# Two-layer graph kernel: clamp, pack and evacuation two halves ahead, a pair's sums stored in three parts

## Chip, cores and metric

One core of one Trainium2 chip. The metric is the device time of one execution in microseconds. The three runs of the kernel before gave 1452.05, 1454.83 and 1456.51, so the median is 1454.83.

## The reference

```
# layer 0: h = relu(layernorm(x));  x = x + ((adj == 1) @ h + h)
# layer 1: h = relu(layernorm(x));  wh = h @ W
#          e[i, j] = leaky_relu(wh[i] . a_src + wh[j] . a_dst, slope 0.01)
#          out = softmax over j of (e where adj > 0, else -1e9) @ wh;  x = x + out + bias
```

x is 8192 x 64 in float32, adj 8192 x 8192 in int32 (256 MB) and sparse: symmetric, with the diagonal set and about one entry in a thousand. Both layers use the same adj.

## The kernel before

**Layer 0** reads adj once. A *row block* is 128 rows, and a *half* is half of its columns, 128 x 4096. A *turn* is four row blocks, eight halves r = 0 to 7; 16 turns make the layer. Each turn is sixteen quarter loads of 1 MB, numbered 0 to 15 in the text, two for each half, that go to four slots (`adj_in`, L385). For each half:

- VectorE (DVE) clamps the two quarters to 0..2 as fp8 (`clamp`, L446, two instructions). That frees the quarters' slots: SyncE's queue (SP) waits at L384 for the clamp of the quarter four back, and then loads into that slot.
- TensorE (PE) packs: 32 small products with powers of two put eight entries of a column into one number in PSUM (`pack`, L626; banks 0 and 1 by turns).
- ScalarE (ACT) takes them to SBUF as 16-bit words (`evacuate`, L770; four places).
- DVE unpacks the words to a mask (`unpack`, four L458), and after each second half keeps one bit of each entry in `words`, for layer 1 (`keep`, L467 and L469).
- PE multiplies the mask with h, which is held in three bf16 parts (`multiply`, 32 products L640); ACT copies the sum out after each second half (`copy_sum`, L779), GpSimd (POOL) adds it to x (`add_sum`, L956 to L959).

Each engine has its own order, written by hand as a body for one turn, with a loop over r. In iteration r, all of them do the clamp, pack and evacuation of half r + 1 (of the next turn's half 0 in iteration 7), and then unpack and multiply half r. Beside that stands, at fixed r, the previous turn's work: the layer norm of four row blocks (`centre` r = 1, `scale` r = 2), the transpose of h (`turn_h` on PE at r = 3, `copy_turned` on ACT at r = 3, L794), the projection (r = 4), `take_wh` (r = 5), and POOL's `base` and `build`, which builds the factors `gparts` of layer 1.

**Pairs.** In turns 5 to 12 (T0 = 5, NE = 8) a part of layer 1 is done early, for the first 16 column blocks of superblock turn - 5. A superblock (four row blocks) has two pairs j = 0, 1 of two row blocks. SP loads s for both (L380) at the start of its body, ahead of the turn's first quarter load, and before that waits until the previous turn's signs are done (`pair_signs`, L378). ACT takes signs, 16 instructions L818 for each pair: j = 0 in iterations 0 and 1, j = 1 in 2 and 3. DVE spreads the kept bits (8 x L317) in iterations 0 and 4 and splits them by sign (L569, L571) in 2 and 5. PE multiplies (L682) in iterations 3 and 4, then 6 and 7, into banks 2 and 3. ACT copies the sums out (`copy_pair`, L827: 4 x 3 x 65 numbers a row, the three being the bf16 parts) in iterations 4 and 7. POOL adds the three parts (`add_pair`, L983 and L987, the second waiting for the store before), and ACT stores the sum (`store_pair`, L832, 128 rows of 1040 bytes) in iteration 7 and in the next turn's iteration 1. Behind turn 12, `between` waits: DVE for the last products, ACT for the last add, which it then stores, and POOL for the stores.

**Layer 1** goes by superblock, in chunks of 16 column blocks: DVE spreads and splits (L317, L341, L344), ACT takes signs (L309), PE multiplies (L360), and `finish` on DVE adds the parts, adds the stored partial sums (L1156; SP loads them at L1052), normalises, and adds to x1 and the bias, which POOL has put together (L1300).

The queues of all engines work in order: a wait holds up all that stands behind it, DMA issues too.

```
                        sp.wait_ge(pair_signs, done(sup * 2 + j))
                    for n, (sup, j) in enumerate(pairs):
                        sp.dma_start(pair_s[:, n, :], s_pairs[sup, j].broadcast_to([P, 2 * P])
                                     ).then_inc(pair_s_in, 16)
                    for m in range(4 * NB):
                        sp.wait_ge(clamped, done(turn * (4 * NB) + m + 1 - 4))
                        sp.dma_start(adj_in[:, m % 4, :],
```

## Time and profile before

| | |
|---|---|
| median of three runs | 1454.83 us |
| the profiled execution | 1459.2 us |
| its span, first to last instruction | 1457.4 us |
| PE busy | 1259.6 us (86%) |
| DVE busy | 1156.1 us (79%) |
| ACT busy | 857.6 us (59%) |
| POOL busy | 365.8 us (25%) |
| read from HBM | 283.20 MB |
| mean granted clock of PE | 0.95 |

Layer 0 ends near 804 us of the span and layer 1 takes the rest, with an overlap at the seam. The page's slices are of 36.4 us each. An engine's idle time counts only where it sets the end of a stage, so the waits of layer 0 are to be read turn by turn.

### The profile page before, as it was taken

How to read it: one execution, taken by the hardware profiler on the slowest of the kernel's cores; microseconds unless marked ns; L12 is line 12 of the kernel's file. 1: busy time of each engine (PE TensorE's matmuls, PEld its weight loads, DVE VectorE, ACT ScalarE, POOL GpSimd, SP SyncE). 2: the span in 40 equal slices, each digit the busy share in tenths (PEclk: the TensorE clock that was granted, in tenths of full speed). 3: DMA queues.
4: the chain of work that ended last, by engine and by line, in shares of the span. 5: the costliest groups of instructions: out<-in, count | busy, mean ns of one | idle time of the engine just before them, and what ended most of it. 6: DMA issues, size and time to landing. Idle time of an engine off the chain costs nothing. (4 is left out here: it accounts for less than half of the span.)

```text
span 1457.4 us, 43332 instructions
## 1 busy us (share of the span) xinstructions
PE 1259.6 (86%) x16613; PEld 1213.5 (83%) x16613; DVE 1156.1 (79%) x2248; ACT 857.6 (59%) x1519; POOL 365.8 (25%) x486
## 2 busy tenths in 40 slices
PE   0677887798889889886887799999999999999997
PEld 0676777688778788886777789999999998999997
DVE  7888888889899998997788667787887766676664
ACT  3222222444553544452222789999899999898992
POOL 3224423325525453554234320000000000000000
PEclk9889999899999899998898899999999999999999
DMA  7799999998899899898999010000100000000000
GB/s 251 299 388 396 403 386 364 348 372 314 347 367 336 320 354 376 314 363 310 391 381 349 20 31 23 23 22 24 39 17 16 16 2 16 16 16 17 2 9 10
DMA packets 77601, 293.20 MB, mean 201 GB/s; under 512 B 31280, under 2 KB 41648, under 8 KB 44736
## 3 DMA queue, kind: packets, MB, share of 16 engines
q1 hardware_dynamic: 55456, 283.17, 51.1%
q10 hardware_dynamic: 22048, 8.64, 2.2%
q8 instruction: 72, 1.18, 0.3%
q14 instruction: 25, 0.20, 0.0%
HBM read 283.20 MB, written 8.59 MB: 200 GB/s over the span
## 5 line engine op out<-in xcount | busy, mean ns | idle before, releaser
L360 PE MATMUL psum<-gparts,arena 128*128 128x195 bf16 x7168 | 619.6, 248 | 14.1 <-issue 13.0
L360 PEld LDWEIGHTS psum<-gparts,arena 128*128 128x128 fp8e4 x7168 | 616.8, 98 | 16.6 <-issue 15.6
L309 ACT ACTIVATE arena<-arena,d_col 128x512 int8<-128x512 f32 x896 | 554.2, 708 | 50.9 <-DVE arena L341 47.2
L640 PE MATMUL psum<-arena 128*128 128x192 bf16 x4096 | 403.0, 263 | 31.9 <-DVE arena L458 27.3
L640 PEld LDWEIGHTS psum<-arena 128*128 128x128 fp8e4 x4096 | 371.2, 105 | 40.8 <-issue 34.2
L446 DVE TENSOR_SCALAR arena<-arena 128x2048 fp8e4<-128x2048 int32 x256 | 331.1, 1318 | 65.8 <-DMA arena<-adj 59.7
L626 PEld LDWEIGHTS psum<-pack,arena 128*128 128x128 fp8e4 x4096 | 115.5, 96 | 139.2 <-issue 137.8
L626 PE MATMUL psum<-pack,arena 128*128 128x16 bf16 x4096 | 122.0, 170 | 124.6 <-DVE arena L446 124.1
L770 ACT ACTIVATE arena<-psum 128x512 uint16<-128x512 f32 x128 | 75.9, 593 | 253.5 <-PE psum L626 243.0
L341 DVE TENSOR_TENSOR arena<-arena 128x2048 uint16<-128x2048 uint16 x112 | 141.4, 1263 | 51.0 <-ACT arena L309 44.7
L317 DVE TENSOR_SCALAR arena<-words 128x512 uint16 (+1 forms) x448 | 97.9, 292 | 95.1 <-PE psum L360 90.6
L458 DVE TENSOR_SCALAR arena<-arena 128x512 uint16<-128x512 uint16 x512 | 150.3, 354 | 7.0 <-ACT arena L770 7.0
L1300 POOL TENSOR_TENSOR arena<-arena,bias_b 128x256 f32<-128x256 f32 x16 | 16.8, 1051 | 520.5 <-DMA arena<-x_rows 493.2
L344 DVE TENSOR_TENSOR arena<-arena 128x2048 uint16<-128x2048 uint16 x112 | 140.5, 1254 | 3.8
L956 POOL TENSOR_TENSOR arena<-arena 128x64 f32<-128x64 f32 x64 | 49.7, 776 | 305.8 <-ACT arena L779 301.3
L682 PE MATMUL psum<-gparts,words 128*128 128x195 bf16 x1024 | 98.4, 255 | 13.9 <-DVE words L571 13.9
L682 PEld LDWEIGHTS psum<-gparts,words 128*128 128x128 fp8e4 x1024 | 92.1, 101 | 16.7 <-issue 15.8
L779 ACT ACTIVATE arena<-psum 128x192 f32<-128x192 f32 x64 | 21.2, 331 | 142.5 <-PE psum L640 142.5
L949 POOL TENSOR_TENSOR arena<-arena 128x256 f32<-128x256 f32 x48 | 50.4, 1049 | 55.5 <-DMA x_rows<-arena 33.0
L818 ACT ACTIVATE words<-gparts,d_col 128x256 int8<-128x256 f32 x128 | 52.7, 494 | 17.1 <-POOL arena L959 16.3
L818 ACT ACTIVATE gparts<-gparts,d_col 128x256 int8<-128x256 f32 x128 | 52.6, 495 | 0.0
L971 POOL CAST gparts<-g_full 128x260 f32 (+1 forms) x64 | 42.4, 690 | 7.9 <-POOL g_full L965 4.2
(108 smaller groups left out, 717.1 us busy)
## 6 DMA issues: line engine op xcount, KB each, us to landing
arena<-adj SPq DMA_DIRECT2D x256, 1024.0 KB, 8.2
arena<-s_row SPq DMA_DIRECT2D x16, 256.0 KB, 3.4
partial_sums<-gparts ACTq DMA_DIRECT2D x17, 130.0 KB, 7.6
arena<-partial_sums SPq DMA_DIRECT2D x8, 260.0 KB, 2.7
arena<-x ACTq DMA_DIRECT2D x16, 128.0 KB, 18.5
x_rows<-arena ACTq DMA_DIRECT2D x16, 128.0 KB, 10.5
wh_rows<-arena ACTq DMA_DIRECT2D x16, 128.0 KB, 12.6
gparts<-s_row SPq DMA_DIRECT2D x16, 128.0 KB, 4.1
```

The lines of the kernel that those rows point to most:

```text
L309: last = nc.scalar.activation(sign[:, h % 2, k, :], s_rows[:, par, :], ACT.Sign, bias=d_col[:, t:t + 1])
L317: last = nc.vector.tensor_scalar(e16[m], w16, by, 0x4040, op, ALU.bitwise_and)
L341: nc.vector.tensor_tensor(l16, e16, g16, ALU.bitwise_and).then_inc(low_ready, 1)
L344: nc.vector.tensor_tensor(e16, e16, l16, ALU.bitwise_xor).then_inc(masks_ready, 1)
L360: last = nc.tensor.matmul(psum[:, 4 * par + b, g * 3 * DE:(g + 1) * 3 * DE], m[:, slot, (h % 2) * HC + k, b * P:(b + 1) * P].bitcast(FP8), ...
L446: nc.vector.tensor_scalar(clamped_adj[:, r % 2, q * HALF // 2:(q + 1) * HALF // 2, :].rearrange("p t i -> p (t i)"), adj_in[:, 2 * (r % 2) ...
L458: last = nc.vector.tensor_scalar(m16[:, :, k, :], words4[:, r % 4, :, :], 6 - 2 * k, 0x4040, ALU.logical_shift_left, ALU.bitwise_and)
L626: last = nc.tensor.matmul(psum[:, r % 2, t * W4:(t + 1) * W4], clamped_adj[:, r % 2, t, :], pack4[:, :], start=True, stop=True)
L640: last = nc.tensor.matmul(psum[:, bank, 0:3 * D], m8[:, t, :], h_parts[:, tt, :, :].rearrange("p c d -> p (c d)"), start=(tt == 0), stop=( ...
L682: last = nc.tensor.matmul(psum[:, 2 + b, g * 3 * DE:(g + 1) * 3 * DE], m[:, t, b * P:(b + 1) * P].bitcast(FP8), gparts[:, t, g, :, :].rear ...
L770: nc.scalar.activation(words4[:, r % 4, :, :].rearrange("p t w -> p (t w)"), psum[:, r % 2, :], ACT.Copy, scale=-1.0, bias=float(TWOS)).th ...
L818: last = nc.scalar.activation(pair_sign[j][:, t, :], pair_s[:, n, :], ACT.Sign, bias=d_col[:, t:t + 1])
```

## The change

1. In iteration r, clamp, pack and evacuation are of half r + 2 (`ahead`); what was half 0's in the preamble is now half 0's and half 1's. Unpack, multiply, the signs and all other steps stay in their iterations, and SP's body is as it was.
2. A pair's sums are stored with their three parts (`partial_dram` three times as large, 128 rows of 3120 bytes for each pair), by ACT right behind its copy, from one of two buffers. `add_pair`, `store_pair` and ACT's `between` fall away.
3. In layer 1, SP loads all three parts (twelve numbers where there were four), POOL adds them in two steps (`add_parts`, 128 x 520 numbers each) ahead of the bias, and DVE adds the result.

```diff
@@ -101,7 +101,7 @@
         psum = ctx.enter_context(nc.psum_tensor("psum", [P, 8, 512], F32))
         x1_dram = nc.dram_tensor("x1_rows", [NS, P, SUP * D], F32, kind="Internal").ap()
         wh_dram = nc.dram_tensor("wh_rows", [NS, P, SUP * D], F32, kind="Internal").ap()
-        partial_dram = nc.dram_tensor("partial_sums", [NE + 1, P, SUP * 2 * DE], F32, kind="Internal").ap()
+        partial_dram = nc.dram_tensor("partial_sums", [NE, P, SUP * 2 * 3 * DE], F32, kind="Internal").ap()
         s_dram = nc.dram_tensor("s_row", [1, N], F32, kind="Internal").ap()
         waited = {e.engine: sem(f"waited_{n}") for n, e in
                   (("act", nc.scalar), ("dve", nc.vector), ("pe", nc.tensor), ("pool", nc.gpsimd))}
...
@@ -162,9 +163,8 @@
         tail = early[:, (NS - 4) * SUP * 3 * DE:]
         pair_s = tail[:, 0:2 * 2 * P].rearrange("p (n i) -> p n i", n=2)
         tail = tail[:, 2 * 2 * P:]
-        pair_acc = tail[:, 0:12 * DE].rearrange("p (n c d) -> p n c d", n=4, c=3)
-        pair_sums = tail[:, 12 * DE:16 * DE].rearrange("p (n d) -> p n d", n=4)
-        pair_sign = [unfilled(NS - 1).bitcast(I8), tail[:, 16 * DE:16 * DE + CT * 2 * P // 4].bitcast(I8).rearrange(
+        pair_acc = tail[:, 0:2 * 12 * DE].rearrange("p (j n c d) -> p j n c d", j=2, n=4, c=3)
+        pair_sign = [unfilled(NS - 1).bitcast(I8), tail[:, 24 * DE:24 * DE + CT * 2 * P // 4].bitcast(I8).rearrange(
             "p (t i) -> p t i", t=CT)]
 
         z_all = early[:, 0:T * P].rearrange("p (t i) -> p t i", t=T)
...
@@ -257,7 +257,15 @@
 
 
         SIGN_AT, SPREAD_AT, SPLIT_AT = ((0, 1), (2, 3)), (0, 4), (2, 5)
-        MULTIPLY_AT, COPY_AT, STORE_AT, ADD_AT = ((3, 4), (6, 7)), (4, 7), (7, 1), (2, 3)
+        MULTIPLY_AT, COPY_AT = ((3, 4), (6, 7)), (4, 7)
+
+        AHEAD = 2
+
+        def ahead(turn, r):
+
+            if r + AHEAD < 2 * NB:
+                return turn, r + AHEAD
+            return None if last_turn(turn) else (turn + 1, r + AHEAD - 2 * NB)
 
         def first(turn):
             return isinstance(turn, int) and turn == 0
...
@@ -523,11 +532,8 @@
                     elif turn:
                         chain.n = count[0] + (TURNS - 2) * LINKS
                     for r in range(2 * NB):
-                        if r < 2 * NB - 1:
-                            if not (first(turn) and r == 0):
-                                clamp(turn, r + 1)
-                        elif not last_turn(turn):
-                            clamp(turn + 1, 0)
+                        if ahead(turn, r):
+                            clamp(*ahead(turn, r))
                         unpack(turn, r)
                         if r % 2 == 1:
                             keep(turn, r // 2)
...
@@ -690,10 +696,8 @@
                 def body(turn, pairs=()):
                     for r in range(2 * NB):
                         pair_products(pairs, r)
-                        if r < 2 * NB - 1:
-                            pack(turn, r + 1)
-                        elif not last_turn(turn):
-                            pack(turn + 1, 0)
+                        if ahead(turn, r):
+                            pack(*ahead(turn, r))
                         if first(turn) and r < 2:
                             pe.wait_ge(h_ready[r], 1)
                         multiply(turn, r)
...
@@ -713,7 +717,8 @@
                             if r == MULTIPLY_AT[n][half]:
                                 multiply_pair(sup, j, half)
 
-                pack(0, 0)
+                for r in range(AHEAD):
+                    pack(0, r)
                 turns(pe, body)
                 pe.wait_ge(w_cat_ready, 1)
                 multiply1(pe, 0, 0, 2, 1)
...
@@ -739,7 +744,8 @@
                     act.sem_inc(s, HEAD)
                 act.sem_inc(s_stored, 16)
                 act.sem_inc(wh_stored, 16)
-                act.sem_inc(pair_stored, 16)
+                for s in pair_stored:
+                    act.sem_inc(s, 16)
                 act.dma_start(w_cat[:, 0:D], weight_w).then_inc(w_in, 16)
                 with nc.allow_non_contiguous_dma(reason="128 numbers"):
                     act.dma_start(a_two, weight_a.rearrange("(k o) c -> o (k c)", k=2)).then_inc(w_in, 16)
...
@@ -823,22 +829,18 @@
                 def copy_pair(sup, j):
                     u = sup * 2 + j
                     wait_apart(act, pair_done, done(u + 1))
-                    wait_apart(act, pair_added, done(u))
-                    nc.scalar.activation(pair_acc.rearrange("p (b g) c d -> p b (g c d)", b=2),
+                    wait_apart(act, pair_stored[j], sup * 16 + 16)
+                    nc.scalar.activation(pair_acc[:, j].rearrange("p (b g) c d -> p b (g c d)", b=2),
                                          psum[:, 2:4, 0:6 * DE], ACT.Copy).then_inc(pair_copied, 1)
-
-                def store_pair(sup, j):
-                    act.wait_ge(pair_added, done(sup * 2 + j + 1))
-                    act.dma_start(partial_dram[sup + 1][:, j * 4 * DE:(j + 1) * 4 * DE],
-                                  pair_sums.rearrange("p n d -> p (n d)")).then_inc(pair_stored, 16)
+                    act.wait_ge(pair_copied, done(u + 1))
+                    act.dma_start(partial_dram[sup][:, j * 12 * DE:(j + 1) * 12 * DE],
+                                  pair_acc[:, j].rearrange("p n c d -> p (n c d)")).then_inc(pair_stored[j], 16)
 
                 def body(turn, pairs=()):
                     sup = turn - 1
                     for r in range(2 * NB):
-                        if r < 2 * NB - 1:
-                            evacuate(turn, r + 1)
-                        elif not last_turn(turn):
-                            evacuate(turn + 1, 0)
+                        if ahead(turn, r):
+                            evacuate(*ahead(turn, r))
                         pair_copies(pairs, r)
                         if first(turn) and r == 0:
                             for stage, k in ((2, 1), (3, 1)):
...
@@ -874,19 +876,14 @@
                         for half in range(2):
                             if r == SIGN_AT[n][half]:
                                 sign_pair(pairs, n, half)
-                        if r == STORE_AT[n]:
-                            store_pair(sup - j, j)
 
                 for stage, k in ((0, 0), (1, 0), (0, 1)):
                     norm_early(stage, k)
                 evacuate(0, 0)
                 for stage, k in ((2, 0), (1, 1), (3, 0)):
                     norm_early(stage, k)
-                def between():
-
-                    store_pair(NE - 1, 1)
-
-                turns(act, body, between)
+                evacuate(0, 1)
+                turns(act, body)
                 store_x1(NS - 1)
                 signs(act, 0, 0, 3, 1)
                 root(NS - 1)
...
@@ -906,7 +903,6 @@
                 link = chain.link
                 pool.sem_inc(sum_added, HEAD)
                 pool.sem_inc(g_built, HEAD)
-                nc.gpsimd.memset(pair_sums, 0.0).then_inc(pair_added, HEAD)
 
                 link(nc.gpsimd.memset(pack4[:, :], 0.0))
                 for k in range(4):
...
@@ -976,25 +972,10 @@
                         link(last)
                     nc.gpsimd.tensor_tensor(wh_sum, wh_sum, wh[:, :, 0:D], ALU.add).then_inc(g_built, 1)
 
-                def add_pair(sup, j):
-
-                    u = sup * 2 + j
-                    pool.wait_ge(pair_copied, done(u + 1))
-                    nc.gpsimd.tensor_tensor(pair_acc[:, :, 1, :], pair_acc[:, :, 1, :], pair_acc[:, :, 2, :], ALU.add
-                                            ).then_inc(pair_chain, 1)
-                    wait_apart(pool, pair_chain, u + 1)
-                    wait_apart(pool, pair_stored, u * 16 + 32)
-                    nc.gpsimd.tensor_tensor(pair_sums, pair_acc[:, :, 0, :], pair_acc[:, :, 1, :], ALU.add
-                                            ).then_inc(pair_added, 1)
-
-                def add_pairs(pairs, r):
-                    for n, (sup, j) in enumerate(pairs):
-                        if r == ADD_AT[n]:
-                            add_pair(sup, j)
-
                 def between():
 
-                    pool.wait_ge(pair_stored, 2 * NE * 16 + 32)
+                    for s in pair_stored:
+                        pool.wait_ge(s, NE * 16 + 16)
 
                 LINKS = 3 + 2 * NB + 5
                 count = [0]
...
@@ -1007,7 +988,6 @@
                     base(turn)
                     for r in range(NB):
                         add_sum(turn, r)
-                        add_pairs(pairs, r)
                     if not first(turn):
                         build(turn - 1)
                     if first(turn):
...
@@ -1152,10 +1132,10 @@
                         dve.sem_inc(sums_ready, 1)
                         if lo:
 
-                            dve.wait_ge(partial_in[par], (s - par) * 8 + 16)
+                            dve.wait_ge(partial_ready, s + 1)
                             link(nc.vector.tensor_tensor(
-                                sums.rearrange("p b g d -> p (b g d)"), sums.rearrange("p b g d -> p (b g d)"),
-                                partial_back[:, par], ALU.add))
+                                sums.rearrange("p b g d -> p (b g) d"), sums.rearrange("p b g d -> p (b g) d"),
+                                partial_back[:, par, :, 0, :], ALU.add))
                         dve.wait_ge(factors_ready, 1)
                         for g in range(2):
                             last = nc.vector.tensor_tensor(
...
@@ -1292,13 +1272,33 @@
             def _(pool):
                 general = pool.value_load(flag[0:1, 0:1], min_val=0, max_val=1)
                 with pool.If(general == 0):
-                    with pool.Fori(0, NS // 2) as pair:
+                    def add_parts(s, par):
+
+                        back = partial_back[:, par]
+                        wait_apart(pool, partial_in[par], (s - par) * 8 + 16)
+                        nc.gpsimd.tensor_tensor(back[:, :, 1, :], back[:, :, 1, :], back[:, :, 2, :], ALU.add
+                                                ).then_inc(partial_chain, 1)
+                        wait_apart(pool, partial_chain, s + 1)
+                        nc.gpsimd.tensor_tensor(back[:, :, 0, :], back[:, :, 0, :], back[:, :, 1, :], ALU.add
+                                                ).then_inc(partial_ready, 1)
+
+                    def add_bias(s, par):
+                        wait_apart(pool, x1_in[par], (s - par) * 8 + 16)
+                        xb = x1_back[:, par]
+                        nc.gpsimd.tensor_tensor(xb, xb, bias_b[:, :].unsqueeze(1).broadcast_to([P, SUP, D]),
+                                                ALU.add).then_inc(biased, 1)
+
+                    with pool.Fori(0, NE // 2) as pair:
                         for par in range(2):
-                            s = pair * 2 + par
-                            wait_apart(pool, x1_in[par], pair * 16 + 16)
-                            xb = x1_back[:, par]
-                            nc.gpsimd.tensor_tensor(xb, xb, bias_b[:, :].unsqueeze(1).broadcast_to([P, SUP, D]),
-                                                    ALU.add).then_inc(biased, 1)
+                            add_parts(pair * 2 + par, par)
+                            add_bias(pair * 2 + par, par)
+                    for s in range(NE // 2 * 2, (NE + 1) // 2 * 2):
+                        if s < NE:
+                            add_parts(s, s % 2)
+                        add_bias(s, s % 2)
+                    with pool.Fori((NE + 1) // 2, NS // 2) as pair:
+                        for par in range(2):
+                            add_bias(pair * 2 + par, par)
 
 
 def kernel(x, adj, L1_gnn_weight_w, L1_gnn_weight_a, L1_gnn_bias):
```

## Rows read from the trace of the kernel before

**Rows 1.** The page: the DMA engines' mean busy share, 40 slices, tenths.

```profile
DMA  7799999998899899898999010000100000000000
```

**Rows 2.** Stretches (us; PE, PEld, DVE, ACT, POOL busy; PEclk, DMA share, GB/s).

```profile
477.80:528.90 51.10, 46.02 (x664) 43.42 (x662) 46.11 (x93) 24.03 (x53) 22.45 (x29) 0.92 0.89 339
...
686.80:731.80 45.00, 35.70 (x537) 32.91 (x535) 36.47 (x73) 10.24 (x19) 17.16 (x27) 0.88 0.89 349
...
731.80:776.00 44.20, 34.21 (x519) 31.03 (x517) 38.03 (x73) 10.24 (x19) 19.58 (x28) 0.89 0.98 387
...
868.00:1457.40 589.40, 571.50 (x6656) 570.00 (x6656) 422.12 (x846) 512.28 (x849) 16.79 (x16) 0.99 0.07 18
```

**Rows 3.** Waits, 272.2 to 630.4 us: total, times, longest.

```profile
ACT words L818 <- POOL arena L959: 15.2, 6, 3.1
...
DVE arena L446 <- DMA arena<-adj: 13.6, 15, 1.4
...
SPq L380 <- ACT gparts L818: 17.3, 7, 4.6
```

**Rows 4.** Timeline of turn 9 to turn 10: start, duration, instruction [idle before].

```profile
473.45 1.23 DVE L446 TENSOR_SCALAR arena<-arena 128x2048 fp8e4<-128x2048 int32 x1 [1.11 <-DMA arena<-adj]
...
495.34 2.35 DVE L446 TENSOR_SCALAR arena<-arena 128x2048 fp8e4<-128x2048 int32 x2
...
498.38 3.29 ACT L818 ACTIVATE gparts<-gparts,d_col 128x256 int8<-128x256 f32 x8
...
501.77 2.35 DVE L446 TENSOR_SCALAR arena<-arena 128x2048 fp8e4<-128x2048 int32 x2
...
501.83 0.86 SPq L380 DMA_DIRECT2D gparts<-s_row  x2
...
503.17 0.35 SPq L385 DMA_DIRECT2D arena<-adj  x1
...
524.72 1.25 DVE L446 TENSOR_SCALAR arena<-arena 128x2048 fp8e4<-128x2048 int32 x1 [1.01 <-DMA arena<-adj]
```

**Rows 5.** Timeline of the boundary behind the pair turns, POOL and DVE.

```profile
681.20 0.65 POOL L987 TENSOR_TENSOR gparts<-gparts 128x260 f32<-128x260 f32 x1 [4.53 <-DMA partial_sums<-gparts]
...
683.12 1.31 DVE L458 TENSOR_SCALAR arena<-arena 128x512 uint16<-128x512 uint16 x4 [5.37 <-ACT arena L770]
```

**Rows 6.** Timeline of DVE at the end of layer 0.

```profile
799.83 1.23 DVE L446 TENSOR_SCALAR arena<-arena 128x2048 fp8e4<-128x2048 int32 x1 [0.55 <-DMA arena<-adj]
...
803.57 0.90 DVE L458 TENSOR_SCALAR arena<-arena 128x512 uint16<-128x512 uint16 x4 [1.58 <-ACT arena L770]
```

**Rows 7.** Timeline of turns 5 and 8: the same marks, DVE and SP.

```profile
264.95 3.00 DVE L446 TENSOR_SCALAR arena<-arena 128x2048 fp8e4<-128x2048 int32 x2
...
423.11 1.23 DVE L446 TENSOR_SCALAR arena<-arena 128x2048 fp8e4<-128x2048 int32 x1
...
448.67 0.86 SPq L380 DMA_DIRECT2D gparts<-s_row  x2
```

**Rows 8.** The instructions of line 385 at 493.5 us, turn 9's load 13.

```profile
L385 SPq DMA_DIRECT2D arena<-adj x1: 345/345/345, 493.5 to 493.5; - x1
...
DMA to landing us min/median/max: 7.2/7.2/7.2
```

**Rows 9.** Timeline of DVE in turn 0.

```profile
41.60 0.89 DVE L458 TENSOR_SCALAR arena<-arena 128x512 uint16<-128x512 uint16 x4
...
45.87 2.36 DVE L446 TENSOR_SCALAR arena<-arena 128x2048 fp8e4<-128x2048 int32 x2
...
52.07 2.83 DVE L446 TENSOR_SCALAR arena<-arena 128x2048 fp8e4<-128x2048 int32 x2
```

**Rows 10.** Groups (count, busy us, mean ns, idle before): POOL's second add.

```profile
L987 POOL TENSOR_TENSOR gparts<-gparts 128x260 f32<-128x260 f32 x16 | 16.8, 1048 | 54.8 <-DMA partial_sums<-gparts 52.1 <-POOL gparts L983 2.8
```

**Rows 11.** Durations, ns min/median/max: POOL's first add, DVE's unpack.

```profile
L983 POOL TENSOR_TENSOR gparts<-gparts x16: 645/695/1719, 305.6 to 676.0; 128x260 f32<-128x260 f32 x16
...
L458 DVE TENSOR_SCALAR arena<-arena x512: 274/286/771, 41.6 to 804.2; 128x512 uint16<-128x512 uint16 x171
```

More of the change, by code:

```diff
@@ L151, in gnn_two_layers @@
         factors = region(61 * KB, 2 * T * 4, F32).rearrange("p (t g) -> p t g", g=2)
-        partial_back = region(54 * KB + 256, SUP * 2 * DE * 4 * 2, F32).rearrange("p (s n) -> p s n", s=2)
+        partial_back = region(62 * KB, 2 * SUP * 2 * 3 * DE * 4, F32).rearrange(
+            "p (s n c d) -> p s n c d", s=2, n=SUP * 2, c=3)
         assert T0 + NE <= NS - 3 and NE % 2 == 0
@@ L281, in gnn_two_layers @@
             sem("pair_s_in"), sem("pair_signs"), sem("pair_edges"), sem("pair_low"), sem("pair_masks"))
-        pair_done, pair_copied, pair_chain, pair_added, pair_stored = (
-            sem("pair_done"), sem("pair_copied"), sem("pair_chain"), sem("pair_added"), sem("pair_stored"))
+        pair_done, pair_copied = sem("pair_done"), sem("pair_copied")
+        pair_stored = [sem("pair_stored0"), sem("pair_stored1")]
+        partial_chain, partial_ready = sem("partial_chain"), sem("partial_ready")
         partial_in, mean_taken = [sem("partial_in0"), sem("partial_in1")], sem("mean_taken")
@@ L1051, in load_partial @@
                     def load_partial(s, par):
-                        sp.dma_start(partial_back[:, par], partial_dram[s + 1]).then_inc(partial_in[par], 16)
+                        sp.dma_start(partial_back[:, par].rearrange("p n c d -> p (n c d)"), partial_dram[s]).then_inc(partial_in[par], 16)
                     def rows(s, par, lo, more=True, partial=False):
```

## The prediction

> **What bounds the kernel now.** I read the page first for the two regimes, then a table of stretches by turn, then the waits of VectorE (DVE), ScalarE (ACT) and SyncE's queue (SP), then the timeline of one turn. The halves of a turn are r0 to r7, its sixteen 1 MB quarter loads Q0 to Q15; half r's clamp reads Q2r and Q2r+1.
>
> The page shows the DMA engines near full up to the end of layer 0 and idle from there on [rows 1]. The table splits layer 0 [rows 2]: an ordinary turn takes 44.2 to 45.0 us with DMA busy up to 0.98, so the adjacency loads bound it; a turn with pair work takes 51.1 us with DMA at 0.89 and DVE busy for 46.1. In layer 1 TensorE (PE) is busy for 571.5 of 589.4 us. In the pair turns DVE still waits 13.6 us for loads [rows 3], so they are not simply DVE's either.
>
> They are a ring [rows 4]. In turn 9, the clamp of Q5 (half 2, done in DVE's iteration r1) has waited for its load and starts at 473.45. DVE then works through until Q12 is clamped: that clamp starts at 501.77 and takes about 1.2. It frees the slot for Q0 of turn 10, which SP issues at 503.17, and the clamp of that turn's Q5 has again waited for its load and starts at 524.72. So 29.7 us of work and 21.6 us of loading make the 51.3.
>
> Inside the ring SP does one thing more. Before Q0 it issues two pair_s loads, for which it waits until the signs of the turn are done. ACT ends them at 498.38 + 3.29 = 501.67, and SP issues at 501.83 [rows 4]. It waits there 17.3 us in seven turns [rows 3], at no cost: Q12 is clamped 1.2 us later.
>
> **The change part by part.**
>
> *Look-ahead.* Every clamp, pack and evacuation moves one half earlier against everything else. The distances among the three stay what they were; only unpack gets slack behind its evacuation, and DVE waits for one twice in the whole run, 5.37 us [rows 5] and 1.58 us [rows 6]. Ordinary turns stay bound by loads.
>
> What doesn't move are the signs of ACT's iteration r3. They follow copy_turned, which needs multiply(3), which needs unpack(3), so they still end at 501.67. But Q12 is now clamped in r4, where Q10 was: start 495.34, end 496.6 [rows 4]. From 496.6 on the slot of Q0 is free, and SP stands before pair_s for 5 us more, with Q0, Q1 and all later loads queued behind it and only Q14 and Q15 in flight. The wait that was hidden becomes the gate.
>
> The new ring is longer, since in r1 DVE now clamps half 3 and so needs Q7, eight loads behind the gate and not six:
> - From that clamp to SP's release lies the work that lay from Q5's clamp to SP's pair_s issue: 501.83 - 473.45 = 28.4 in turn 9 [rows 4], 448.67 - 423.11 = 25.6 in turn 8 [rows 7], the longest and the shortest of turns 6 to 11. I use their mean, 27.5.
> - SP issues two loads, 0.86 [rows 4], and Q0 about 0.2 later: 1.05.
> - Eight loads. From Q0's issue to Q5's clamp it was 21.55 [rows 4], less 0.14 from landing to clamp; two more at 2.7 (43 to 45 us for 16 [rows 2]) make 26.8. Built up instead: two loads from an empty queue take from 492.25 to 500.7, 8.4 (Q13 is issued at 493.5 and lands 7.2 later [rows 8]); six more are 16.2; a pair's store grows from 130 to 390 KB and two fall in here instead of one, 0.65 MB at 387 GB/s [rows 2], 1.7; pair_s 0.7. That is 27.0. Since Q2 finds its slot free sooner, I take 26.6; ends 24.5 (the larger stores cost nothing) and 28.5.
>
> The ring is 27.5 + 1.05 + 26.6 + 0.14 = 55.3 us, 4 over today's, and there are seven: the gates of turns 6 to 12, since turn 5's is open from the start and turn 13 has none. Ends: 53.0 and 57.
>
> *Start.* Half 2's clamp moves from 45.87 to where the first unpack stands, 41.60 [rows 9]. But ACT's copy of the second half's parts now waits behind evacuate(0, 2), so DVE's next step waits for clamp 2.4, pack 1.0, evacuation 0.6 and copy 1.9, and half 3's clamp comes at 50 instead of 52.07. Loads gain between 2.1 and 4.3; I take 2.8.
>
> *Sums of a pair.* Removed from layer 0 are 32 adds on GpSimd (POOL), some 1.05 us each, and its 52.1 us of waiting for the store [rows 10]. POOL isn't on the ring. Where it shows is the boundary behind the pair turns: L987 waits until 681.20, ACT behind it, DVE's unpack for 5.37 [rows 5]. That goes, and late next are the loads. ACT's copy and DMA issue stay; the copy's new wait is for a store issued a turn ago, so nothing, and queued behind it are only evacuations already two halves ahead.
>
> POOL's adds also delay DVE, whose unpack piece takes 286 ns at the median and 771 at most, as L983 takes 695 and up to 1719 [rows 11]. Two of a turn's four adds lie in the ring's working stretch, 1.3 us at their shortest: 0 to 9 us in seven rings. Most of DVE's instructions there are at their short time, so I take 2.
>
> *Layer 1.* There are 16 POOL adds of 128x520, twice the elements of those of 1.05 us: 34 us in 589, where POOL works 16.8 [rows 2]. Eight loads are three times as large, at a DMA share of 0.07. DVE's own add keeps its size. PE sets the pace: 0, at worst +2.
>
> **The sum** goes by the last load. In turn 5 the clamps of Q4 and Q5 end at 267.95 [rows 7], so Q5's starts near 266.6; Q7's comes 5.2 later, less 2.8: 269.0. Seven rings: 656.1. To the same place of turn 13, ungated, at DVE's pace (51.1 less 1.9 of load waits, and 0.8 allowed for its wait for the last products): 706.1. Then 40 loads at 2.79 (45.00 + 44.20 for 32 [rows 2]): 817.7, against 799.83 [rows 6], +17.9. Behind the last clamp DVE has one more unpack, a keep and take_wh, 2.7, and no wait of 1.58: +1.1. POOL: -2. Together +17. The profiled execution took 1459.2 (span 1457.4), 4.4 above the median of 1454.8; it would be 1476, and the median **1472**.
>
> **Rivals.**
> (1) The gate costs nothing, and the kernel is **faster**: pair turns lose half their load waits, 7 us, the boundary 5.4, start and tail 1.7, POOL 1: 1440. For it speaks that POOL's delays, for which ACT waits 15.2 us before signs [rows 3], go. Against: the signs of r3 hang on unpack(3), not on POOL. It decides from a ring under 52.8 us, where loss and gains meet.
> (2) The gate holds, but with stretches like turn 8's and stores that add nothing: rings of 52 to 53.4, 1450 to 1459.
> (3) The larger stores alone: 0.52 MB a turn is 1.35 us, eight turns 11, less 5.4 and 1.7: 1459. DMA at 0.89 has room, so little of it.
> (4) POOL's adds delay DVE by their whole length and DVE is what counts: 32 x 0.65 is 21 us, with the boundary and the start 28: 1427. Against: the short times above, and the load waits. The Trainium skill (SBUF — State Buffer, "SBUF: two separate sides") has this as a rule: a GpSimd operation and a two-port one of DVE hold the shared port pair one at a time, for the whole instruction. The extremes in rows 11 agree; how often the two meet, no row tells.
>
> **Numbers.** Gate in force, rings of 53.4 to 57: 0.62, own range 1456 to 1483. (2) 0.09, (3) 0.04. (1) 0.21, (4) 0.04. A measurement of this kernel can tell about 0.3%, 4.4 us, from no change: slower 0.62, same 0.12, faster 0.26. The range of 1441 to 1483 leaves out (4), the far half of (1) and rings over 57.
>
> **What would show it.** Right: pair turns of 54 to 56 us; SP's release before pair_s still right behind ACT's signs, with Q0 issued right behind it and Q12's clamp some 5 us past; DVE's load waits in pair turns up from 13.6 to over 35; no unpack wait at the boundary. Wrong: pair turns of 50 or less; Q0 issued long after pair_s; layer 1 longer by more than 2.

## The result and the profile after

The changed kernel takes 1488.34 us at the median of four runs (1486.66 to 1489.92), the kernel before 1455.32 beside it (1452.05 to 1456.51). The ratio is 1.0226, interval 1.0205 to 1.0247: 33.0 us slower. The profiled execution took 1488.21, at its median, with a span of 1486.4; that of before stood 3.9 above its median, so the +33.0 of the medians is +29.0 in the two traces.

The page of the changed kernel: the DMA engines by slices, then its DMA issues (count, KB each, us to landing).

```profile
DMA  8899999887897898799999002111110000000000
...
partial_sums<-gparts ACTq DMA_DIRECT2D x16, 390.0 KB, 9.5
arena<-partial_sums SPq DMA_DIRECT2D x8, 780.0 KB, 4.5
```

Over the pair turns, slices 8 to 19, there are three sevens, where [rows 1] have eights and nines. The next view has the stretches of turns 8 and 9, each from one clamp of Q7 to the next, and layer 1 from the place where [rows 2] begin it (columns as there):

```profile
435.48:491.25 55.77, 47.77 (x661) 45.10 (x660) 44.03 (x93) 24.29 (x53) 18.24 (x27) 0.88 0.86 328
491.25:545.93 54.68, 47.19 (x657) 44.64 (x656) 43.60 (x92) 24.30 (x53) 18.86 (x27) 0.88 0.86 332
...
891.17:1486.40 595.23, 573.77 (x6656) 572.07 (x6656) 430.29 (x846) 512.45 (x849) 43.42 (x32) 0.99 0.09 25
```

A pair turn went from 51.1 us to 55, with DVE less busy (43.6 for 46.1) and DMA down from 0.89 to 0.86. Layer 1 is 5.8 longer, PE's own work there only 2.3. The waits from 272 to 660 us (total, times, longest):

```profile
DVE arena L455 <- DMA arena<-adj: 44.3, 42, 2.0
...
DVE words L326 <- PE psum L688: 19.0, 7, 3.6
ACT words L824 <- POOL arena L955: 18.7, 7, 3.4
...
SPq L389 <- ACT gparts L824: 55.0, 7, 8.6
```

Two of them answer to [rows 3]: DVE's wait for loads went from 13.6 to 44.3, SP's wait for the pair signs from 17.3 to 55.0. The timeline of turn 9, to be laid beside [rows 4]:

```profile
511.76 2.36 DVE L455 TENSOR_SCALAR arena<-arena 128x2048 fp8e4<-128x2048 int32 x2
...
545.93 1.25 DVE L455 TENSOR_SCALAR arena<-arena 128x2048 fp8e4<-128x2048 int32 x1 [1.00 <-DMA arena<-adj]
...
515.49 3.29 ACT L824 ACTIVATE gparts<-gparts,d_col 128x256 int8<-128x256 f32 x8
...
520.12 0.36 ACTq L836 DMA_DIRECT2D partial_sums<-gparts  x1
...
518.95 0.86 SPq L389 DMA_DIRECT2D gparts<-s_row  x2
520.09 25.36 SPq L394 DMA_DIRECT2D arena<-adj  x11
```

Q12's clamp ends at 512.99 (the first of the two that start at 511.76). ACT's signs end at 515.49 + 3.29 = 518.78, SP issues pair_s at 518.95 and Q0 only at 520.09, 7.1 us after its slot came free. The clamp of turn 10's Q7 waits for its load and starts at 545.93.

Where the 29.0 us of the traces lie:

| stretch | before | after | difference |
|---|---|---|---|
| start to Q7's clamp in turn 5 | 275.8 | 272.0 | -3.8 |
| seven rings, to Q7's clamp in turn 12 | 357.4 | 383.1 | +25.7 |
| to Q7's clamp in turn 13 | 57.2 | 51.7 | -5.5 |
| to the end of the last clamp | 110.6 | 114.1 | +3.5 |
| to layer 1's first product | 10.1 | 14.6 | +4.5 |
| layer 1, its first 1024 products | 104.4 | 108.2 | +3.8 |
| the rest | 541.9 | 542.7 | +0.8 |

### The profile page after: what moved, and what is told of

Read it like the earlier page. It is cut to its first block and busy times, and to the rows that moved or that the text cites. A ratio compares the mean times of both kernels' runs of the same rounds, so it can differ in the third digit from the quotient of the medians.

```text
span 1486.4 us, 43236 instructions
## 1 busy us (share of the span) xinstructions
PE 1284.4 (86%) x16613; PEld 1236.9 (83%) x16613; DVE 1143.8 (77%) x2248; ACT 857.8 (58%) x1519; POOL 350.8 (24%) x469
## 3 DMA queue, kind: packets, MB, share of 16 engines
q1 hardware_dynamic: 55456, 287.43, 50.3%
## 5 line engine op out<-in xcount | busy, mean ns | idle before, releaser
L646 PE MATMUL psum<-arena 128*128 128x192 bf16 x4096 | 432.9, 274 | 18.3 <-DVE arena L467 9.9
L646 PEld LDWEIGHTS psum<-arena 128*128 128x128 fp8e4 x4096 | 396.6, 110 | 30.4 <-issue 19.7
L455 DVE TENSOR_SCALAR arena<-arena 128x2048 fp8e4<-128x2048 int32 x256 | 321.4, 1276 | 101.3 <-DMA arena<-adj 89.1
L326 DVE TENSOR_SCALAR arena<-words 128x512 uint16 (+1 forms) x448 | 103.4, 303 | 118.9 <-PE psum L369 114.4
L353 DVE TENSOR_TENSOR arena<-arena 128x2048 uint16<-128x2048 uint16 x112 | 145.8, 1302 | 3.8
L467 DVE TENSOR_SCALAR arena<-arena 128x512 uint16<-128x512 uint16 x512 | 142.6, 339 | 2.1 <-PE psum L646 2.1
L952 POOL TENSOR_TENSOR arena<-arena 128x64 f32<-128x64 f32 x64 | 43.7, 683 | 419.8 <-ACT arena L785 414.7
L688 PE MATMUL psum<-gparts,words 128*128 128x195 bf16 x1024 | 94.0, 249 | 1.9 <-DVE words L577 1.9
L945 POOL TENSOR_TENSOR arena<-arena 128x256 f32<-128x256 f32 x48 | 41.7, 869 | 61.3 <-DMA x_rows<-arena 35.7
L1279 POOL TENSOR_TENSOR arena<-arena 128x520 f32<-128x520 f32 x8 | 11.1, 1390 | 180.3 <-DMA arena<-partial_sums 150.7
```

The costliest lines, as they stand in the source:

```text
L326: last = nc.vector.tensor_scalar(e16[m], w16, by, 0x4040, op, ALU.bitwise_and)
L353: nc.vector.tensor_tensor(e16, e16, l16, ALU.bitwise_xor).then_inc(masks_ready, 1)
L455: nc.vector.tensor_scalar(clamped_adj[:, r % 2, q * HALF // 2:(q + 1) * HALF // 2, :].rearrange("p t i -> p (t i)"), adj_in[:, 2 * (r % 2) ...
L467: last = nc.vector.tensor_scalar(m16[:, :, k, :], words4[:, r % 4, :, :], 6 - 2 * k, 0x4040, ALU.logical_shift_left, ALU.bitwise_and)
L646: last = nc.tensor.matmul(psum[:, bank, 0:3 * D], m8[:, t, :], h_parts[:, tt, :, :].rearrange("p c d -> p (c d)"), start=(tt == 0), stop=( ...
L688: last = nc.tensor.matmul(psum[:, 2 + b, g * 3 * DE:(g + 1) * 3 * DE], m[:, t, b * P:(b + 1) * P].bitcast(FP8), gparts[:, t, g, :, :].rear ...
```

## The experiments

The marks of this table were read from the trace of each kernel. The ring is the mean of seven, from turn 5 to turn 12, clamp of Q7 to clamp of Q7. The other marks are means over turns 6 to 11: work is from Q7's clamp to the end of ACT's signs, load from the issue of the next turn's Q0 to the landing of its Q7, gate is that issue less the end of Q12's clamp. Tail is from the last clamp to layer 1's first product, and the last column is the time of layer 1's first 1024 products.

| kernel | median (runs) | ratio, interval | ring | work | load | gate | tail | first 1024 |
|---|---|---|---|---|---|---|---|---|
| before | | | 51.06 | | 27.14 | 0.18 | 10.1 | 104.4 |
| after | 1488.34 (4) | 1.0226, 1.0205 to 1.0247 | 54.72 | 27.45 | 25.78 | 6.86 | 14.6 | 108.2 |
| e1, both, gate moved | 1459.50 (10) | 1.0035, 1.0017 to 1.0054 | 50.74 | 27.27 | 28.62 | 0.18 | 14.5 | 106.8 |
| e2, sums alone | 1453.65 (10) | 0.9986, 0.9964 to 1.0007 | 50.07 | | 27.31 | 0.18 | 9.9 | 105.8 |
| e3, look-ahead alone | 1466.49 (9) | 1.0077, 1.0053 to 1.0101 | 52.29 | 26.53 | 24.22 | 5.56 | 14.4 | 104.7 |
| e5, look-ahead alone, gate moved | 1456.07 (12) | 0.9999, 0.9983 to 1.0014 | 50.31 | 27.34 | 27.31 | 0.18 | 15.8 | 105.2 |
| e7, before with late signs | 1507.59 (4) | 1.0357, 1.0330 to 1.0384 | 56.97 | | | 8.80 | 9.4 | 103.8 |
| e10, after, stores elsewhere | 1475.58 (4) | 1.0150, 1.0102 to 1.0198 | 53.45 | 27.29 | 24.37 | 6.93 | 14.7 | 106.9 |
| e9, after, small stores | 1476.85 (4) | 1.0141, 1.0090 to 1.0191 | 54.15 | 27.65 | 24.86 | 7.12 | 15.2 | 103.4 |

In the expectations, theory A is the one of the prediction: SP's wait for the pair signs, ahead of Q0, has become the gate. Each other theory is told where it first stands. The store of a pair and its load in layer 1 are as in the changed kernel unless something else is said.

**The parts apart, and the gate undone.** e1 is the changed kernel with one step of SP moved; e2 and e3 are the two parts of the change by themselves.

```diff
-                    if pairs:
...
-                        sp.wait_ge(pair_signs, done(sup * 2 + j))
-                    for n, (sup, j) in enumerate(pairs):
-                        sp.dma_start(pair_s[:, n, :], ...
                     for m in range(4 * NB):
+                        if pairs and m == 4:
...
+                            sp.wait_ge(pair_signs, done(sup * 2 + j))
+                            for n, (sup, j) in enumerate(pairs):
+                                sp.dma_start(pair_s[:, n, :], ...
```

> The changed kernel, but SP waits for the last turn's signs and issues the two pair_s loads behind the turn's fourth quarter load, not ahead of the first. Theory A (that wait is the gate of a ring of 54.7 us): pair turns fall to about 50 us, Q0 is issued right behind Q12's clamp, and seven rings give back about 7 x 4.4 = 31 us: 1457. Theory B (the three times larger stores slow the loads): pair turns stay at 54 or more, 1485 or more. Theory C (a pipeline one half deeper is slower by itself, in the products' clock and at the tail): most of it stays, over 1475.

1459.5. 28.8 us of the 33 are gone with that step. The timeline of its turn 9, SP, DVE and ACT:

```profile
495.64 2.36 DVE L455 TENSOR_SCALAR arena<-arena 128x2048 fp8e4<-128x2048 int32 x2
...
498.89 3.29 ACT L824 ACTIVATE gparts<-gparts,d_col 128x256 int8<-128x256 f32 x8
...
493.83 11.32 SPq L394 DMA_DIRECT2D arena<-adj  x5
505.52 0.92 SPq L390 DMA_DIRECT2D gparts<-s_row  x2
```

The signs end as late after Q12's clamp as in the changed kernel (502.18 against 496.87, 5.3 us; there 5.8), but SP issues pair_s only behind Q3. Its load Q0 alone, from the view of that line:

```profile
L394 SPq DMA_DIRECT2D arena<-adj x1: 346/346/346, 497.1 to 497.1; - x1
...
DMA to landing us min/median/max: 6.8/6.8/6.8
```

So Q0 goes out at 497.05, right behind the clamp that frees its slot. The ring is back at 50.7. The kernel isn't quite back: the ratio of 1.0035 is clear of 1, and the tail is still 14.5.

e2 keeps the sums and sets the look-ahead back:

```diff
-        AHEAD = 2
+        AHEAD = 1
```

> Only the second part of the change: clamp, pack and evacuation one half ahead as before, a pair's sums stored in three parts and added in layer 1. Theory A: the gate is hidden again, pair turns near 51; the boundary's 5.4 us go, layer 1 costs 5 (the collision of GpSimd's adds with the first finish, 2.6, and TensorE's lower clock behind it, 2.4): 1455, between 1451 and 1460. Theory B: pair turns of 53 or more, 1470 or more.

1453.65, not told apart from before. e3 is the kernel before with `AHEAD = 2` and `ahead` in DVE's, PE's and ACT's bodies; sums and stores stay as they were.

> Only the first part: clamp, pack and evacuation two halves ahead, the pair's sums added by GpSimd in layer 0 as before. Theory A: rings of 53.5 to 54.5 (the smaller stores save up to 1), tail 4.5 longer, layer 1 as before: 1474 to 1480. Theory B: pair turns of 51, 1455 to 1462.

1466.49, with rings of 52.3: the gate is there (5.6 us), but costs half of what it does in the changed kernel. The parts don't add up: -2.7 and +10.1, together +33. Something of the sums counts only where the ring is gated.

e5 closes the square, e3 with e1's move of SP's step:

> The kernel before with the look-ahead of two alone, and the wait for the pair signs with its two loads moved behind quarter load 4. Theory A (the gate is what the look-ahead costs): rings 50.3 to 51.0 where the look-ahead with its gate had 52.3, so 7 x 1.3 to 2 less, 9 to 14, from 1466.5: 1453 to 1458; the tail stays at 14.4 (4.5 over before) and layer 1 stays at 46.4 to 46.7 between its products 512 and 1024. Rival R (the rings of the look-ahead alone are longer for another reason, such as the two more halves in flight or PE at a lower clock): the ring stays at 52 or more and the time at 1464 or more.

1456.07, ratio 0.9999, rings of 50.3, all as theory A has it. Its tail (15.8 for 14.4) and its products 512 to 1024 of layer 1 (48.4 us for 46.4 to 46.7) took longer than expected. The look-ahead without its gate neither gains nor costs in all. The gate costs 0.8% with the old sums (e3 to e5: seven rings, 2.0 each) and 1.9% with the new ones (after to e1: 4.0 each). The changed kernel has one such turn without the gate, as turn 13 has no pair_s to load: from Q7's clamp in turn 12 to that in turn 13 it took 51.7 us, and 54.2 to 55.8 from each of the seven to the next.

**Late signs in the kernel before.** e7 takes the last eight signs of pair 1 an iteration later, and nothing else.

```diff
-        SIGN_AT, SPREAD_AT, SPLIT_AT = ((0, 1), (2, 3)), (0, 4), (2, 5)
+        SIGN_AT, SPREAD_AT, SPLIT_AT = ((0, 1), (2, 4)), (0, 4), (2, 5)
```

> The kernel before, with the second half of pair 1's signs on ScalarE in iteration 4 instead of 3: the same work, the signs end some 4 us later. Theory A: the wait ahead of Q0, hidden by 1.2 us so far, becomes the gate, by about 3 us a turn in seven turns: 1472 to 1482, pair turns near 54. Theories B and C: nothing in depth or traffic changes, so 1453 to 1458.

1507.59, far over theory A's 1482. The timeline of its turn 9:

```profile
523.62 2.35 DVE L446 TENSOR_SCALAR arena<-arena 128x2048 fp8e4<-128x2048 int32 x2
...
532.21 1.22 DVE L569 TENSOR_TENSOR words<-words,gparts 128x2048 uint16<-128x2048 uint16 x1 [3.84 <-ACT gparts L818]
...
531.68 0.49 ACT L818 ACTIVATE gparts<-gparts,d_col 128x256 int8<-128x256 f32 x1
...
532.34 0.86 SPq L380 DMA_DIRECT2D gparts<-s_row  x2
533.48 0.96 SPq L385 DMA_DIRECT2D arena<-adj  x2
```

Q12's clamp ends at 524.84 and the signs end at 532.18. That is 7.3 behind the clamp, and by the mean of turns 6 to 11 8.7 later than before where I had allowed 4, since ACT's evacuation, its copy of the pair and the wait for the projection stand ahead of them. SP releases Q0 right behind, so the gate is there without either part of the change. But the edit does more than to bring it about: DVE's split waits for the same signs, 3.8 to 4.1 us in each pair turn. Turn 13 has no gate (its Q0 is issued 0.18 behind Q12's clamp), and still the stretch from Q5's clamp in turn 12 to Q5's in turn 13 grew from 49.9 to 54.4, by 4.5. The seven gated ones grew by 5.8 each, 41 us of the 51 (57.2 from 51.4, at the same mark). So most of the loss would have come without the gate, and e7 doesn't show what the gate costs; that rests on e1, e3 and e5.

**What the stores do to a gated ring.** In e9 each store and each load of partial sums has a third of its size and DVE adds that third in one step; it leaves out two thirds of the partial sums. In e10 all bytes are stored, but both stores of a turn are issued in ACT's iteration 2 of the next turn. (In turn 5, where nothing is there to be stored yet, they go to an extra place.)

```diff
-                    act.dma_start(partial_dram[sup][:, j * 12 * DE:(j + 1) * 12 * DE], ...
+                    act.dma_start(partial_dram[sup][:, j * 4 * DE:(j + 1) * 4 * DE], ...
```

> The changed kernel, storing and loading only the first third of what a pair's copy holds (130 KB a pair), at the same places, with one add on DVE in layer 1 and none on GpSimd. It leaves out two thirds of the partial sums. Theory S (the size of the stores lengthens the ring, since they land among its loads): rings of 52.3 us as with the sums added in layer 0, 7 x 2.4 = 17 us less, and 3 less in layer 1: 1467 to 1471. Rival P (what matters is where the store stands on ScalarE, right behind the copy): rings of 54 or more, 1483.

```diff
                     act.wait_ge(pair_copied, done(u + 1))
-                    act.dma_start(partial_dram[sup][:, j * 12 * DE:(j + 1) * 12 * DE], ...
+                def store_pairs(sup):
+                    act.wait_ge(pair_copied, done(sup * 2))
+                    for j in range(2):
+                        act.dma_start(partial_dram[sup][:, j * 12 * DE:(j + 1) * 12 * DE], ...
...
+                    if pairs and r == 2:
+                        store_pairs(pairs[0][0])
```

> The changed kernel with both stores of a turn, at full size, issued in ScalarE's iteration 2 of the next turn, where the load queue runs empty. Theory S2 (stores cost the ring only as far as they share the stretch from the gate to load 7): rings near 53, 1476 to 1480. Rival (any 0.8 MB a turn costs its transfer time wherever it stands): rings of 54.5, 1488.

e10 came out at 1475.58, with rings of 53.5: theory S2, 0.4 below its range. e9 came out at 1476.85, between its two expectations: its rings of 54.2 are rival P's, and 4.7 of its gain lie in the first 1024 products of layer 1. e10's stores in turn 9 (those of the changed kernel's turn 9 are at 520.12, in the timeline above, and 541.8):

```profile
L839 ACTq DMA_DIRECT2D partial_sums<-gparts x2: 344/344/344, 496.2 to 496.7; - x2
...
DMA to landing us min/median/max: 7.5/7.8/8.2
```

In the changed kernel pair 0's store is issued 0.03 us after Q0, at the gate. Q0 lands 7.7 us after its issue there (mean of the same six rings), 6.3 in e3. In e10 the stores lie ahead of the gate, Q0 lands in 6.5 and the eight loads take 24.4 and not 25.8. So moving the stores gives back 1.4 us of load time in each ring, of the 1.6 between the changed kernel and e3, and shrinking them in place (e9) 0.9. The rest of the difference to e3, 0.9 us of work, is due neither to the stores' size nor to their place: 0.8 stays in e10 and 1.1 in e9.

**Where layer 1 loses.** In e4 and e11 POOL adds nothing of the partial sums; DVE adds the three parts one by one in its finish (e4 on the changed kernel, e11 on e2).

```diff
-                            link(nc.vector.tensor_tensor(..., partial_back[:, par, :, 0, :], ALU.add))
+                            for c in range(3):
+                                link(nc.vector.tensor_tensor(..., partial_back[:, par, :, c, :], ALU.add))
```

> The changed kernel, but in layer 1 DVE adds the three stored parts itself (three instructions for one) and GpSimd only the bias. Theory L (layer 1 lost 4.9 us as GpSimd's adds held up the first finish by 2.6, which left TensorE idle and at its lower clock for another 2.4): the first chunks lose some 2 instead of 5, total 1484 to 1486. Rival (the three times larger loads are late): no change, 1488.

1490.26, ratio 1.0237 (1.0199 to 1.0276).

> One half ahead as before, the sums stored in three parts, and DVE adding all three in layer 1: the second part of the change without GpSimd's adds. The boundary's 5.4 us and most of the cost in layer 1 go: 1450 to 1453, against 1453.65 with GpSimd's adds.

1458.81, ratio 1.0028 (1.0010 to 1.0046). Both expectations missed. The first 1024 products took 108.2 and 107.8, so nothing was won there. (In e4 product 768 comes 0.8 later than in the changed kernel, counted from the first, and the 64 behind it take 0.7 less.) The next 3072 took 268.5 and 267.7 where all kernels above take 262.7: two more adds in each of the following finishes, and PE waits for them.

e13 holds POOL's adds back until DVE has finished the superblock before; e12 is e2, and e14 is e1, with that and with e10's stores.

```diff
                         back = partial_back[:, par]
+                        pool.wait_ge(rows_out, done(s))
```

> The changed kernel, except that in layer 1 GpSimd starts on a superblock's parts only when DVE's finish of the one before is done. Theory L: the second group of 512 products falls from 51.4 us to 48 to 49.5, the total to 1485 to 1487. Rival (the first superblock's own adds, which come late after GpSimd's late start, are the cost): 51 or more, 1488.

> One half ahead as before and the sums in three parts, with both stores issued in the next turn's iteration 2, and GpSimd's parts of a superblock added only when the finish before it is done. In the one-half version the ring is 50.1 us (27.1 of work to the signs, 1.5, 21.3 of six loads). Theory S2: the six loads take 1 us less, rings of 49 to 49.5, and layer 1 gets back 2 to 3: 1442 to 1449. Rival (this ring is DVE's by now, not the loads'): no gain from the stores, 1450 to 1453.

> Two halves ahead with the pair_s loads behind the fourth quarter load, the stores in the next turn's iteration 2 and the adds of layer 1 delayed: everything found to cost, except what the deeper pipeline itself costs at the end of layer 0 (4.4 us). Rings of 49.5 to 50.5: 1450 to 1455, no better than the same with one half ahead.

1493.41, 1467.71 and 1468.36, ratios 1.0271, 1.0082 and 1.0101: all three missed, by 6 to 19 us. In each the same 3072 products take 271.7 to 271.9, 9 more than before. The stores' new place won nothing in rings that aren't gated: 51.0 in e12 (e2 50.1) and 50.5 in e14 (e1 50.7). The timeline of e13 behind a finish, POOL and DVE:

```profile
977.61 1.11 POOL L1280 TENSOR_TENSOR arena<-arena 128x520 f32<-128x520 f32 x1 [31.11 <-DVEq L1160]
978.90 1.14 POOL L1283 TENSOR_TENSOR arena<-arena 128x520 f32<-128x520 f32 x1 [0.18 <-POOL arena L1280]
...
977.75 3.99 DVE L326 TENSOR_SCALAR arena<-words 128x512 uint16 x8 [0.40 <-DVE arena L1159]
```

My wait had placed the adds where DVE is pressed most, on the spread that PE's next chunk hangs on: it takes 3.99 us beside them, and 1.71 by itself (the changed kernel, 933.08). For the first superblock, where the loss of the changed kernel lies, the wait does nothing, as there is no finish before it.

## Why the prediction was wrong

The forecast was +17.0 in the traces' measure and 1472 as the median; measured were +29.0 and 1488. The direction and its mechanism, the gate and the ring behind it, were right; the terms around them failed. Of the 12.0 us that the forecast lacks in the traces' measure, 3.0 are the start, 2 the gain for POOL's adds, 3.0 the turns 12 to 15, 3.4 the tail and 4.6 layer 1, and the rings give 4.0 back.

**The gate: right.** SP's release stayed right behind the signs, Q0 followed in 1.1 us, and DVE waited 44.3 us for loads where I asked for over 35. e1 shows it by cause: take the wait from ahead of Q0 and 29 us go. e5 does so for the look-ahead alone. e7, the kernel before with late signs, has the gate and 51 us more, but most of those not by the gate.

**The ring: right, 55.3 forecast and 54.7 measured.** Work from Q7's clamp to the signs' end was 27.45 (forecast 27.5 to SP's issue just behind), signs to Q0 1.31 (1.05 from pair_s's issue), eight loads 25.8 (26.6). Rival 2, stores that add nothing and rings of 52 to 53.4, is what the look-ahead alone gives (e3); rival 1 is its gate away (e5), and even then without a gain. For rivals 3 and 4 there is e2, with the larger stores and without POOL's adds in layer 0. It took 1453.65, where rival 3 by itself has 1459 and rival 4 has 1427: so rival 4 is out, and if the stores cost something there, as much was gained elsewhere.

**The boundary: right.** From Q7's clamp in turn 12 to Q7's in turn 13 it was 57.2 and is 51.7, and DVE no longer waits there for an evacuation. But it isn't the sums' alone: either part does it by itself (e2 51.0, e3 51.1).

**Start: the step that failed first.** "Loads gain between 2.1 and 4.3." The changed kernel's DVE in turn 0:

```profile
41.66 2.35 DVE L455 TENSOR_SCALAR arena<-arena 128x2048 fp8e4<-128x2048 int32 x2
...
49.83 2.35 DVE L455 TENSOR_SCALAR arena<-arena 128x2048 fp8e4<-128x2048 int32 x2
...
56.03 2.83 DVE L455 TENSOR_SCALAR arena<-arena 128x2048 fp8e4<-128x2048 int32 x2
```

Half 3's clamp came at 49.83 (forecast 50). But half 4's came at 56.03, 0.55 before its old time, and Q12's ended at 66.40 for 66.39. From half 3's clamp to Q12's DVE works without a pause (in the kernel before with one, of 0.9 us): a clamp done earlier only changes the order of its work. I costed two clamps and not the queue behind them. In turn 5 Q7 was clamped at 272.0 where the sum had 269.0. The -2 for POOL isn't seen as a shorter work leg either (27.45 for 27.5). Turns 12 to 15 took 3.0 more than the sum has, which no run explains. Against rings 4 us shorter in all than forecast, the last load is at +19.9 and not +15.9.

**Tail: +1.1 forecast, +4.5 measured.** "Behind the last clamp DVE has one more unpack, a keep and take_wh, 2.7." ACT's and DVE's rows there, to be laid beside [rows 6]:

```profile
826.09 1.02 DVE L467 TENSOR_SCALAR arena<-arena 128x512 uint16<-128x512 uint16 x4 [2.08 <-PE psum L646]
...
832.96 1.23 DVE L350 TENSOR_TENSOR arena<-arena 128x2048 uint16<-128x2048 uint16 x1 [3.28 <-ACT arena L318]
...
826.01 0.33 ACT L785 ACTIVATE arena<-psum 128x192 f32<-128x192 f32 x1 [1.96 <-PE psum L646]
...
827.86 4.99 ACT L318 ACTIVATE arena<-arena,d_col 128x512 int8<-128x512 f32 x8
```

Now two halves stand to be unpacked and multiplied behind the last clamp. DVE waits 2.08 for PE to give back a mask buffer, ACT's copy of the sums waits for the same products, and layer 1's first signs stand behind that copy: they start 6.9 us after the last clamp ends, before 2.4. DVE's split then waits 3.28 for them. I counted the queue of one engine, DVE's, and the late one was ACT's. All kernels with a look-ahead of two have a tail of 14.4 to 15.8, all with one 9.3 to 10.1.

**Layer 1: 0, at worst +2, forecast; +4.6 measured.** "PE sets the pace." It does but for one place, the first finish:

```profile
904.33 1.10 POOL L1279 TENSOR_TENSOR arena<-arena 128x520 f32<-128x520 f32 x1 [29.60 <-issue]
905.61 1.88 POOL L1282 TENSOR_TENSOR arena<-arena 128x520 f32<-128x520 f32 x1 [0.18 <-POOL arena L1279]
...
908.14 1.65 POOL L1279 TENSOR_TENSOR arena<-arena 128x520 f32<-128x520 f32 x1
...
904.45 2.07 DVE L353 TENSOR_TENSOR arena<-arena 128x2048 uint16<-128x2048 uint16 x1
...
909.01 2.37 DVE L1141 TENSOR_TENSOR arena<-arena 128x260 f32<-128x260 f32 x2 [0.18 <-DVE arena L1136]
```

POOL begins its layer 1 at 904.33, 12.3 us behind DVE's first instruction there (before: 10.0), and does the adds of two superblocks back to back while DVE splits and finishes. DVE's L353 takes 2.07 beside them for 1.23, its L1141 2.37 for 0.77. The waits of this stretch, 892 to 935 us:

```profile
ACT arena L318 <- DVE arena L350: 5.2, 1, 5.2
PE psum L369 <- DVE arena L353: 5.1, 1, 5.1
```

PE waits 5.1 us at product 768, before 1.1, and then runs the next 64 products in 7.8 us for 5.5. The wait alone overstates the loss, since PE gets there sooner than before: product 768 comes 83.9 us behind the first, before 82.5. So the 3.8 are 1.4 of delay and 2.4 of slower products behind the wait. Not all of it is the sums': e5, with the old layer 1, waits 2.9 there and then takes 7.1 for the 64. By the first 1024 products the look-ahead alone costs 0.3 to 0.8 and the whole change 3.8; e9, without POOL's adds and with small loads, is at 103.4. But e4, without POOL's adds and with the full loads, is at 108.2, so POOL is not the only way to lose them: two more adds of DVE's cost as much. (e4's other theory, large loads that come late, isn't it: its first two land at 894.2 and 896.5, and its DVE adds them from 905.48.)

**The interaction.** The sum had the larger stores as 1.7 us inside the eight loads, and that size was right (1.6 between the changed kernel and e3, 1.4 of it shown by e10). What it didn't say is that the ring pays this price in full only behind a gate. Alone the sums cost nothing (e2), so neither part by itself gives warning of the +33. With the look-ahead but without its gate they cost little: e1 against e5 is 0.4% (1.0035 and 0.9999, intervals apart), 0.4 us in a ring though the eight loads there take 1.3 longer, and 1.6 in the first 1024 products; behind the gate, after against e3, it is 1.5% and 2.4 us in a ring.

**The base.** The forecast took the profiled execution of before as 4.4 above the median and carried that over. The changed kernel's own profiled execution lies at its median, which makes 4 us of the 16 between forecast and median.

**Open.** Why the look-ahead alone has 26.5 us of work in its rings and the kernels with the new sums 27.3 to 27.7. In the changed kernel DVE waits 19.0 us for PE's pair products before a spread, in e3 3.2 over the same turns. But e5, ungated and with the old sums, has 27.3 too with only 8.5 of that wait, so neither the sums nor that wait can be the whole cause. No run told it apart.

No kernel here beats the kernel before: e2 and e5 aren't told from it.

## What to carry to other kernels

When a step that frees a buffer moves earlier, read the queue that refills the buffer: a wait that stood there at no cost, because the buffer came free later, can become the gate, and its remedy is its place in the queue (here four loads further down). Before a look-ahead is costed, count what every engine, not only the one that moved, has behind the last item: the work is the same and only its order changes, so here it gained nothing at the start and paid 4.5 us at the end. A transfer that is free while loads run ahead can cost its length once each round begins with an empty queue: here 1.4 to 1.6 us for stores that alone cost nothing. And an experiment that brings a cause about should be read for who else waits for the step that it moves: e7's late signs held up DVE as well.

## What the runs showed of the hardware

- DVE and POOL side by side held each other up more than the medians of [rows 11] suggested: eight DVE instructions of 128x512 uint16 took 1.71 us alone, and 3.99 (e13) and 4.07 (the changed kernel, at 921.59) beside POOL's 128x520 f32 adds, whose own time was 1.1 to 2.1 each. By the rule of the Trainium skill (SBUF — State Buffer, "SBUF: two separate sides"), that the shared port pair serves one of them at a time when DVE's instruction is a two-port one, such a loss is to be expected. The traces agree in the sizes: DVE lost 2.3 us in e13 beside two adds of 2.25 together. No run shows the ports themselves.
- PE's wait of 5.1 us at product 768 was followed by 64 products in 7.8 us instead of 5.5. The granted clock over that stretch:

```profile
905.00:933.80 28.80, 23.72 (x251) 23.09 (x249) 25.00 (x44) 23.62 (x40) 10.59 (x9) 0.88 0.16 47
```

  The clock is 0.88 of the upper level (2.4 GHz) there, against 0.99 for the whole of layer 1. The loss is in one piece, which begins within PE's wait:

```profile
917.60:924.40 6.80, 4.97 (x31) 4.59 (x32) 6.73 (x8) 6.25 (x11) 3.67 (x3) 0.50 0.41 153
```

  That is the lower level, 1.2 GHz, for 6.8 us. Of ten kernels with a wait of 2.8 us or more at that product, nine show slow products behind it (7.1 to 7.9 us for 64) and one, e2 with 3.5, doesn't.
